# Output stores on another queue, a rearranged beginning and an earlier place for completed rows in a two-layer graph kernel

### What is the reference?

```python
h = relu(layernorm(x))
S = (h @ W_l) @ (h @ W_r).T
O = softmax(S) @ h @ W_h @ W_g
x = x + adj @ h + gamma * O
h = relu(layernorm(x))
scale = sum(d_list * filt * d_list, axis=0)
out = x + adj @ (scale[:, None] * (adj @ (h @ weight))) + bias
```

### What does the change do?

The four stores of each finished output block move from ScalarE's queue to SyncE's, at fixed places among the loads; those of the last block are shared, two on each queue. ScalarE instead issues the loads of x tiles 8 to 15. The moments of tiles 0 to 15 are computed in one pass and not two, with three waits between the steps and not five; VectorE normalises tiles 4 to 7 and 12 to 15, ScalarE the others of the first half; the last four tiles of the second half go from VectorE to GpSimd. The key groups get PSUM banks of their own (the last four are turned two at a time), several splits move to other steps, the table of the exponential is loaded by an early call, and TensorE gets extra transposes whose result is not used. On VectorE a completed block of rows is finished before the next low part and not after it. Lines that only declare semaphores are left out below.

```diff
+    KEY_BANK = (2, 3, 4, 5, 2, 3, 6, 7)
...
         @block.sync
-            for g in range(2):
-                for q in range(NQ):
-                    sp.dma_start(xs[SQ * q:SQ * (q + 1), 8 * g:8 * g + 8, :], xq[0, q][:, 8 * g:8 * g + 8])\
-                      .then_inc(x_in[g], 16)
+            for q in range(NQ):
+                sp.dma_start(xs[SQ * q:SQ * (q + 1), 0:8, :], xq[0, q][:, 0:8]).then_inc(x_in[0], 16)
...
+            def store(i, qs):
+                c = DONE[8 + i][2]
+                sp.wait_ge(out_ready, i + 1)
+                for q in qs:
+                    dst = out.rearrange("(h q j k s) d -> h q k s j d", h=2, q=NQ, j=CT, k=4)[c // 4, q, c % 4]
+                    sp.dma_start(dst, outb[i % 2][SQ * q:SQ * (q + 1)]).then_inc(stored[i % 2], 16)
+            stores = {DONE[8 + i][0] // LU + 5: i for i in range(7)}
             for m in range(10, LOADS2):
                 load2(m)
+                if m in stores:
+                    store(stores[m], range(NQ))
...
+            store(7, (2, 3))
...
         @block.gpsimd
-            for g in range(4):
-                stat_low(g)
+            def x_norm(t0):
+                pool.wait_ge(rstd_ok, 2)
+                for t in range(t0, t0 + 4):
+                    nc.gpsimd.tensor_scalar(xs[:, t, :], xs[:, t, :], xmom[:, 2, t:t + 1], xmom[:, 1, t:t + 1],
+                                            ALU.subtract, ALU.mult).then_inc(norm_pool, 1)
+                pool.wait_ge(norm_pool, 4)
+                nc.gpsimd.tensor_scalar(xs[:, t0:t0 + 4, :], xs[:, t0:t0 + 4, :], 0.0, None, ALU.max)\
+                  .then_inc(relu_pool, 1)
+            x_norm(HT + 12)
+            stat_low(0)
+            stat_low(1)
             for n in range(-1, ONE + 16):
                 for u in first_units(n + 1):
                     low(u)
+                if n in (8, 9):
+                    stat_low(n - 6)
...
         @block.vector
             def mean_and_var(m, s):
-                link(nc.vector.tensor_tensor(m[0], s[:, :, 1], s[:, :, 4], ALU.add))
-                link(nc.vector.tensor_tensor(m[1], s[:, :, 1], s[:, :, 4], ALU.subtract))
+                nc.vector.tensor_tensor(m[0], s[:, :, 1], s[:, :, 4], ALU.add)
+                nc.vector.tensor_tensor(m[1], s[:, :, 1], s[:, :, 4], ALU.subtract)
                 link(nc.vector.tensor_tensor(m[3], s[:, :, 2], s[:, :, 5], ALU.add))
-                link(nc.vector.tensor_scalar(m[2], m[0], 0.5, None, ALU.mult))
+                nc.vector.tensor_scalar(m[2], m[0], 0.5, None, ALU.mult)
                 link(nc.vector.scalar_tensor_tensor(m[4], m[1], 0.25, m[1], ALU.mult, ALU.mult))
...
+            dve.wait_ge(x_in[0], 16 * NQ)
+            x_stats(0, 8)
+            dve.wait_ge(x_in[1], 16 * NQ)
+            x_stats(8, HT)
+            x_moments(0, HT)
             dve.wait_ge(pe_setup, 1)
             nc.vector.tensor_copy(wT[:, 0:2, :], misc[0][:, 0:2 * D].rearrange("p (a d) -> p a d", a=2))\
               .then_inc(products_ok, 1)
-            dve.wait_ge(x_in[0], 16 * NQ)
-            x_stats(0, 8)
-            x_moments(0, 8)
+            x_rstd(0, 0, HT)
+            x_norm(4)
+            x_norm(12)
...
-            x_rstd(0, 0, 8)
-            dve.wait_ge(x_in[1], 16 * NQ)
-            x_stats(8, HT)
-            x_moments(8, HT)
-            key_low(0)
-            x_rstd(1, 8, HT)
-            x_norm(HT - 4)
-            key_low(1)
+            for g in range(4):
+                key_low(g)
             dve.wait_ge(x_in[2], 16 * NQ)
-            x_stats(HT, TILES)
-            key_low(2)
-            key_low(3)
+            x_stats(HT, HT + 12)
+            query_low(0)
+            x_stats(HT + 12, TILES)
             x_moments(HT, TILES)
-            query_low(0)
-            x_rstd(2, HT, TILES)
+            x_rstd(1, HT, TILES)
...
-                if b == 1 and v == 0:
+                if b == 1 and v < 4:
                     dve.wait_ge(hT_raw, 8)
-                    dve.wait_ge(stat_lo_ok, 4)
+                    dve.wait_ge(stat_lo_ok, v + 1)
...
-                if n == 0:
-                    x_norm(TILES - 4)
-                if 3 <= n < 7:
+                if n in (3, 5):
                     key_low(n + 1)
+                    key_low(n + 2)
...
                 for y in second_units(n):
+                    if y - 2 in done_at:
+                        rows_done(done_at[y - 2][0])
                     if 0 <= y + 2 < TWO:
                         low2(y + 2)
-                    if y - 2 in done_at:
-                        rows_done(done_at[y - 2][0])
...
         @block.scalar
+            for q in range(NQ):
+                act.dma_start(xs[SQ * q:SQ * (q + 1), 8:HT, :], xq[0, q][:, 8:HT]).then_inc(x_in[1], 16)
...
-            x_std(0, 8)
+            x_std(0, HT)
             act.wait_ge(rstd_ok, 1)
-            x_norm(0, 8)
-            act.wait_ge(xvar_ok, 2)
-            x_std(8, HT)
-            key_high(0)
-            act.wait_ge(rstd_ok, 2)
-            x_norm(8, HT - 4)
-            key_high(1)
-            key_high(2)
-            key_high(3)
-            act.wait_ge(xvar_ok, 3)
-            x_std(HT, TILES)
+            x_norm(0, 4)
+            x_norm(8, 12)
+            for g in range(4):
+                key_high(g)
+            act.wait_ge(h_act, 4)
+            act.wait_ge(relu_ok, 1)
+            stat_high(0)
             query_high(0)
             act.wait_ge(h_act, 8)
-            stat_high(0)
-            act.wait_ge(rstd_ok, 3)
+            act.wait_ge(relu_ok, 2)
+            stat_high(1)
+            act.wait_ge(xvar_ok, 2)
+            x_std(HT, TILES)
+
+            nc.scalar.activation(small[:, 139:140], eps_sb[:, 0:1], ACT.Exp)
+            act.wait_ge(rstd_ok, 2)
             x_norm(HT, HT + 8)
...
-            def store(k):
-                _, kind, c = DONE[k]
-                if kind == "out":
-                    act.wait_ge(out_ready, k - 7)
-                    for q in range(NQ):
-                        dst = out.rearrange("(h q j k s) d -> h q k s j d", h=2, q=NQ, j=CT, k=4)[c // 4, q, c % 4]
-                        act.dma_start(dst, outb[k % 2][SQ * q:SQ * (q + 1)]).then_inc(stored[k % 2], 16)
+            def store_last():
+                act.wait_ge(out_ready, 8)
+                for q in (0, 1):
+                    dst = out.rearrange("(h q j k s) d -> h q k s j d", h=2, q=NQ, j=CT, k=4)[LAST // 4, q, LAST % 4]
+                    act.dma_start(dst, outb[1][SQ * q:SQ * (q + 1)]).then_inc(stored[1], 16)
...
-                if n == 0:
-                    act.wait_ge(h_act, HT - 4)
-                    act.wait_ge(relu_ok, 1)
-                    stat_high(1)
...
-                if 3 <= n < 6:
+                if n in (3, 5):
                     key_high(n + 1)
-                if n == 6:
-                    key_high(7)
-                    act.wait_ge(h_act, HT + 4)
+                    key_high(n + 2)
+                if n == 8:
+                    act.wait_ge(h_act, 16)
                     stat_high(2)
-                if n == 7:
-                    act.wait_ge(h_act, HT + 8)
-                    act.wait_ge(relu_ok, 2)
+                if n == 9:
+                    act.wait_ge(h_act, 20)
+                    act.wait_ge(relu_pool, 1)
                     stat_high(3)
...
-                    if y - 3 in done_at:
-                        store(done_at[y - 3][0])
+                    if y == TWO:
+                        store_last()
...
         @block.tensor
+            def keep_busy(count):
+                for _ in range(count):
+                    tr(one[0][:, 0:P], ident[:, :], ident[:, :])
...
+            keep_busy(20)
...
+            keep_busy(14)
...
-            for _ in range(18):
-                tr(one[0][:, 0:P], ident[:, :], ident[:, :])
+            keep_busy(6)
...
             for g in range(4):
-                if g < 3:
-                    pe.wait_ge(h_act, 4 * g + 4)
+                if g % 2 == 0:
+                    pe.wait_ge(h_act, 2 * g + 4)
                 else:
-                    pe.wait_ge(relu_ok, 1)
-                    pe.wait_ge(keyT_done, 1)
+                    pe.wait_ge(relu_ok, g // 2 + 1)
                 h_turn(g)
+            keep_busy(12)
...
-                if 2 <= n < 6:
-                    g = n + 2
-                    if g < 7:
-                        pe.wait_ge(h_act, 4 * g)
-                    else:
-                        pe.wait_ge(relu_ok, 2)
-                    pe.wait_ge(keyT_done, g - 2)
-                    h_turn(g)
+                if n == 2:
+                    pe.wait_ge(h_act, 12)
+                    h_turn(4)
+                    pe.wait_ge(h_act, 16)
+                    h_turn(5)
+                if n == 4:
+                    pe.wait_ge(h_act, 20)
+                    h_turn(6)
+                    pe.wait_ge(relu_pool, 1)
+                    h_turn(7)
...
-                if n < ONE and at == 6 and c + 2 < BLOCKS:
```

(47 more changed lines are left out.)

### What does the profiler show before the change?

How to read it: one execution, slowest core, us unless ns; L and a number is a source line. 1 busy time by engine, 2 the same in 40 slices (tenths; PEclk the granted TensorE clock), 3 DMA queues, 4 the chain that set the end, 5 groups by cost and what they waited for, 6 DMA issues and landing times.

```text
span 1090.6 us, 14834 instructions
## 1 busy us (share of the span) xinstructions
PE 1056.0 (97%) x5266; PEld 877.0 (80%) x5266; DVE 840.8 (77%) x1336; ACT 720.4 (66%) x1033; POOL 331.4 (30%) x151
## 2 busy tenths in 40 slices
PE   4799999999999999999999999999999999999998
PEld 3588888888888888888888888887878888887776
DVE  5868788788778878878788787778885666588886
ACT  4756667657666667666666756857884555577774
POOL 0454545545544545445445545101000000000000
PEclk7899999999999999999999999999999999999999
DMA  9368978968978879889789788787997776699991
GB/s 204 94 164 218 236 193 201 281 182 215 259 193 219 245 203 229 225 210 242 206 212 250 218 210 306 255 356 322 411 349 301 261 277 229 236 351 390 384 360 39
DMA packets 120729, 270.95 MB, mean 248 GB/s; under 512 B 8016, under 2 KB 94800, under 8 KB 113232
## 3 DMA queue, kind: packets, MB, share of 16 engines
q1 hardware_dynamic: 115760, 267.77, 80.0%
q10 hardware_dynamic: 4896, 2.23, 0.7%
HBM read 195.00 MB, written 74.97 MB: 248 GB/s over the span
## 4 chain that ended last, share of the span: by engine, by line
PE 82%; DVE 7%; ACT 5%; issue 3%; ACTq 1%; POOL 0%; DMA 0%; DVEq 0%
PE bank L941 15%; PE bank L953 10%; PE bank L966 5%; PE bank L968 5%; PE bank L981 5%; PE bank L983 5%; PE bank L967 5%; PE bank L982 5%; PE bank L1048 4%; PE bank L1050 4%; PE bank L1049 4%; PE bank L1053 4%; PE bank L1055 4%; PE bank L1054 3%; ACT asplit L801 1%
## 5 line engine op out<-in xcount | busy, mean ns | idle before, releaser
L366 POOL TENSOR_TENSOR asplit<-turned,asplit 128x1024 fp32r<-128x1024 f32 x128 | 306.5, 2395 | 321.3 <-ACT asplit L733 321.3
L742 ACT ACTIVATE probT<-bank 128x512 fp32r<-128x512 f32 x256 | 138.9, 595 | 191.7 <-PE bank L953 191.4
L495 DVE TENSOR_SCALAR_CACHE_REDUCE slots<-bank 128x1024 f32<-128x1024 f32 x128 | 156.4, 1222 | 107.0 <-PE bank L941 104.9
L941 PE MATMUL bank<-keys,qsplit 128*128 128x512 f32 x768 | 203.2, 401 | 6.3 <-DVE slots L495 4.9
L521 DVE TENSOR_TENSOR probT<-bank,probT 128x512 fp32r<-128x512 f32 x256 | 163.3, 678 | 25.4 <-ACT probT L742 24.0
L941 PEld LDWEIGHTS bank<-keys,qsplit 128*128 128x128 f32 x768 | 144.3, 192 | 37.6 <-DVE slots L495 3.0
L515 DVE STREAM_TRANSPOSE turned<-adj_raw 128x1024 f32<-128x1024 f32 x128 | 158.9, 1242 | 1.9 <-DMA adjT<-turned 1.6
L733 ACT ACTIVATE asplit<-turned 128x1024 fp32r<-128x1024 f32 x128 | 135.4, 1058 | 34.0 <-PE bank L983 33.3
L751 ACT ACTIVATE slots<-slots,small 128x1024 f32<-128x1024 f32 x128 | 147.7, 1154 | 4.0 <-DVE small L502 3.9
L953 PEld LDWEIGHTS bank<-ident,slots 128*128 128x128 f32 x1024 | 119.3, 140 | 18.1 <-ACT slots L751 1.4
L953 PE MATMUL bank<-ident,slots 128*128 128x128 f32 x1024 | 132.6, 272 | 1.0 <-ACT slots L751 1.0
(11 more groups left out here) (156 smaller groups left out, 1783.2 us busy)
## 6 DMA issues: line engine op xcount, KB each, us to landing
adj_raw<-in_adj_dram SPq DMA_DIRECT2D x128, 512.0 KB, 8.6
adjT<-turned SPq DMA_DIRECT2D x128, 512.0 KB, 5.4
slots<-adjT SPq DMA_DIRECT2D x32, 2048.0 KB, 9.6
adj_raw<-adjT SPq DMA_DIRECT2D x24, 2048.0 KB, 9.6
xw_dram<-xw_new SPq DMA_DIRECT2D x14, 256.0 KB, 8.0
xb<-in_x_dram SPq DMA_DIRECT2D x32, 64.0 KB, 6.3
x_dram<-xb SPq DMA_DIRECT2D x8, 256.0 KB, 6.3
keys<-xw_dram SPq DMA_DIRECT2D x2, 1024.0 KB, 11.6
```

Source lines behind the costliest of these rows:

```text
L366: nc.gpsimd.tensor_tensor(a_lo[n % 2], turned[n % NT], a_hi[n % 2].bitcast(f32), ALU.subtract)\
L495: nc.vector.tensor_scalar(slot[slot_of[b][j][i]], scores_of(n)[:, :], -1.0, None, ALU.mult, ALU.min, accum_out=pmin[:, v:v + 1]).then_inc( ...
L941: last = mm(sco_ps[:, 512 * f:512 * (f + 1)], a, k[:, col:col + 512], start=s, stop=e)
```

### How fast was the old version?

| | |
|---|---|
| median of 3 runs | 1092.99 us (1092.27 to 1093.29) |
| the profiled execution | 1092.39 us, span 1090.6 us |
| TensorE matmul busy | 1056.0 us (97%) |
| VectorE busy | 840.8 us (77%) |
| ScalarE busy | 720.4 us (66%) |
| GpSimd busy | 331.4 us (30%) |
| mean granted TensorE clock | 0.989 |
| bytes moved | 270.95 MB, 248 GB/s |

### What did the forecast say?

Past the beginning TensorE was taken to set the pace, so only its waits or lower clock could be won: 8 (beginning) + 3.4 (stores) + 0.9 (end), about 12 us, giving 1080.7 us, range 1075 to 1087.

### Did it help?

Faster: a run takes 1.8% less time than it did.

The changed kernel takes 1072.84 us (median of four runs, 1072.59 to 1073.05) beside 1092.74 us of the kernel before: a ratio of 0.9818, 95% interval 0.9804 to 0.9833, or 19.9 us less. The forecast was 1080.7 us, with a range from 1075 to 1087: the direction was right, the forecast gain was too small.

A forecast was written before the change was run, and what follows sets the result against it.

The forecast's parts named there:

- Finishing completed rows ahead of the low part: Output blocks, VectorE: completed rows ahead of the low part cost VectorE nothing, since that low part waits for ScalarE.
- Stores on ScalarE: Output blocks: each store held ScalarE's queue about 1.8 us; TensorE's seven waits for the following low part, 3.4 us, vanish.
- The beginning: First layer's start: earlier statistics, keys and scores, less some payback, gain net 5 to 10 us, estimate 8.
- Its steps: Beginning: rstd near 10.4 us, keys near 17, scores near 20, first turning of probabilities near 41 to 43.
- The later high and low parts pay some of it back: Beginning, steps 8 and 9: the high and low parts now there give back some of the gain; no separate size.
- GpSimd's normalising frees the second score: Beginning: VectorE's normalising of the last four tiles, 3.16 + 0.43 us, held the second score; GpSimd, waiting then anyway, takes it.
- The end: Last block's store: four issues took 1.79 us in a row; two on each queue save 0.9 us.
- Waiting stores in SyncE's queue could delay loads: Dense-transfer stage: stores delay loads and GpSimd's normalising is late for the last keys; about 1096 us; same 0.04, slower 0.04.

### Why was the prediction too small?

The measured gain of 19.9 us has two main causes. About 7 to 10 us come from the beginning: scores start at 22.0 and not at 25.0 us, the first turning of probabilities at 44.1 and not at 49.7, and adj's first unit follows without a wait. About 9.6 us come from the second layer and the end, and there the place of the completed rows is the main cause. The prediction gave the beginning 8 us and these two 4.3, so most of what it lacked lies in the second layer. With the rows alone put back behind the low part, the changed kernel took 1076.1 instead of 1072.8 us; with the stores alone put back on ScalarE, 1074.2. From the first to the last of the sixteen times that a completed sum is taken, four kernels needed:

| | rows behind the low part | rows ahead of it |
|---|---|---|
| stores on ScalarE | 310.0 us (the kernel before) | 301.4 us |
| stores on SyncE | 304.6 us | 301.1 us (the changed kernel) |

The rows alone give 8.6 us, the stores alone 5.4, both together 8.9: the two do not add, because in the blocks with a store either one is enough (but for one block, 0.43 us).

- **Finishing completed rows ahead of the low part counted for nothing in the sum: this is the step that failed.** The prediction saw that the low part there waits for ScalarE, and took that as a reason why the move costs VectorE nothing, which held; it was also the reason for a gain, and the sum had no term for it. VectorE's 1.1 us of finishing rows stood behind an idle time of 1.11 us instead of in it, and the following low part came late. TensorE lost 0.41 to 0.46 us in each of the first eight blocks, about 3.5 us in all, with no listed wait.
- **Stores on ScalarE cost the 3.4 us of TensorE's seven listed waits: mis-sized.** The waits were there, and the seven issues held ScalarE for 1.8 to 2.5 us (the 1.8 of the prediction is the last store's). But the seven periods from one output block to the next were 5.6 us longer before than after, since a stall costs more than its listed wait: in one block that was 0.58 us, and the period was 0.92 longer. And the store is only half of the cause: with the rows finished in time, stores on ScalarE cost 0.43 us in one block, where the issue took 2.9 us, and nothing in the others.
- **The beginning gains 8 us, 5 to 10: held.** By medians it is 7.7 us, the difference between the changed kernel (1072.8 us) and one with the old beginning and the new second layer (1080.6), and 8.9 by their ratios to the kernel before (0.9818 and 0.9900). In the two profiled executions of before and after it is 10.2, since the old beginning's clock was at its lower level until 58.9 us in that one; in another execution of the same beginning it was back at 51.0 us, and against that one it is 7.2. It is shown as a whole only: three of its parts (the order of the high and low parts, the four tiles on GpSimd, the added transposes) were put back singly and cost 1.1 to 1.8 us each by the medians, too little to tell them apart.
- **Its steps were less good than its sum.** Scores were expected near 20 us and started at 22.0. VectorE's first statistics waited for the loads until 7.85 us; they began at 6.05 before. That two queues now load x at the same time is a likely reason; it was not tried. The first turning of probabilities was expected at 41 to 43 us and came at 44.1, a lead of 5.65 us where 6.7 to 8.7 were expected. The rest of the 10.2 us came with adj's first unit, at a place where the prediction had counted a loss: that the sum held is in part luck.
- **The later high and low parts pay some of it back: wrong in sign, as far as shown.** In the kernel before, two subtractions of GpSimd of 2.4 us each stood ahead of adj's first low part, and TensorE waited 2.07 us for it and then ran at the lower level of its clock, 1.2 GHz, until 58.9 us. Put back ahead of it in the changed kernel, they cost 1.7 us by the medians, with a wait of 1.0 us in the trace; the intervals of the two ratios (0.9831 to 0.9863 and 0.9804 to 0.9833) just overlap, so the sign rests on that wait.
- **GpSimd's normalising frees the second score: it does, but no gain from it is shown.** With the four tiles back on VectorE the second pass over scores came 2.7 us later and the fourth 1.2, as much as the first, which stands ahead of these tiles. The time was 1074.6 us, the single runs from 1072.4 to 1075.1. Nor was GpSimd waiting then: in the kernel before it was subtracting from 25.27 us, and with the tiles ahead of it that subtraction began at 29.27, without a delay that reached adj's first unit.
- **The end gains 0.9 us: about right.** From the last sum to the end of the span it fell from 5.6 to 4.9 us, 0.7.
- **Waiting stores in SyncE's queue could delay loads: did not happen.** TensorE has no wait on a low part after 800 us, with the DMA engines busy for their whole time between 960 and 1020 us.
- **The range.** 1075 to 1087 us ended 2.2 us above the result. Its lower end is a gain of 18.0 us, 3.7 more than the beginning's upper bound of 10 with the 3.4 of the stores and the 0.9 of the end. The second layer and the end alone went 5.3 beyond these two terms (9.6 against 4.3).

### What carries over to other kernels?

Where work repeats in blocks, compare the period of a block with the sum of its work, not only the list of waits: a stall shorter than the overlapping end of an instruction is in no list, and eight of them were about 3.5 us here. Where an engine idles just before an instruction, ask which later instruction of its queue could run in that time; an in-order queue turns idle time and work of the same length into a delay. Two delays that meet in one slack are not a sum: remove the one that is free first, and measure the other again.

### What did the runs show of the hardware?

The clock is not the kernel's alone to decide. The same beginning, instruction for instruction, had TensorE at the lower level from 52.1 to 58.9 us in one execution and from 47.6 to 51.0 in another, and the second layer's first completed sum was taken 3.0 us apart. Between adj's first matmul and the second turning of probabilities, 14 of 18 matmuls began at the lower level in the one and none in the other. The Trainium skill, "TensorE: Matmul & The Clock Gate", section "What's actually happening", says of the slow matmuls at a kernel's start that their count varies from run to run of one kernel. The traces agree, with 14 against none, further into the kernel. What an edit of the beginning is worth below about 3 us cannot be read from one execution.

GpSimd held VectorE. In the kernel with the last four tiles back on VectorE, an addition of 128 x 16 elements on VectorE, 0.18 us elsewhere, took 1.41 us and ended at 24.17 us, just after a GpSimd subtraction that ended at 24.12. Four normalisations took 3.16 us beside such a subtraction in the kernel before, and 1.11 without. VectorE's statistics, with one input, ran at 0.22 us each under the same subtraction. The Trainium skill, "SBUF — State Buffer", section "Who interferes with whom", says that the two engines share a pair of ports under a lock held for a whole instruction, and that a VectorE instruction with two SBUF inputs contends for it, that operations such as these normalisations can take the pair too, and that one with a single input outside such modes does not. The traces agree, with 1.41, 3.16 and 0.22 us.
